# Tensor product pass: 221 destinations and 9 rounds by dense sums in place of 136 and 7, up to two pieces a slot, a ring of eight one-hots

## The chip, the cores and the metric
One Trainium2 chip, one of its cores. The metric is the device time of the whole kernel in microseconds (us), the median of the runs.

## The reference
A graph network of four layers over 6250 nodes of 128 features and 200,000 edges sorted by destination. The destinations are drawn as 6250 times the square of a uniform number, so the first nodes have far more edges than the rest. Each layer normalises x, applies a ReLU and adds what it computes to x. The second layer is the one the change touches:

```python
summand = _tensor_product(x[i], edge_attr, [w0, w1, w2, w3, w4])   # per edge, nine attributes
out = jax.ops.segment_sum(summand, j, num_segments=x.shape[0])     # by destination
return out / float(np.sqrt(NUM_NEIGHBORS))
```

The tensor product is linear in the edge's source features and in its nine attributes. So it can be done after the sum over edges: for each destination and each of the nine attributes c, sum attribute c times the source row over the edges, then multiply by a 128x128 matrix `w_mix[:, c, :]` and add over c.

## The kernel before
The pass (`tensor_pass`, line 2840) has two ways to make these nine sums per destination, and runs them side by side.

**By gathers.** The edges are cut into 49 rounds of four groups of 1024 edges, a group into eight tiles of 128. For a tile, GpSimd gathers the 128 source rows from memory (`rows`, line 3037, an indirect DMA a tile), VectorE makes the one-hots of the destinations times the attributes (`hoty`, line 3126, once a group), and TensorE multiplies the two (`sums`, line 3257). ScalarE copies the sums (`agg`, line 3069), TensorE applies the nine matrices (`mix`, line 3273) and moves the result to its nodes (`place_sums`, line 3284), and VectorE adds it to `acc`. Pairs of tiles are called slots, so a group has four; TensorE does `place_sums` and `mix` after the last sums of a group. `rows` has room for four groups, but the fifth gather of a group also waits until the sums of the group before are done (semaphore `summed`, in the listing's GpSimd block), so that GpSimd is at most about half a group ahead.

**By dense sums** (class `Dense`, line 1177). The edges are sorted, so the first `NODES` destinations own the first edges, and the first `SKIP` rounds, whose edges all belong to them, need no gathers: `R = sh.rounds - dense.SKIP`. For each of these nodes, its edges are loaded in tiles (`caps`: enough for 4.5 standard deviations above the mean number). A *visit* is one tile: VectorE makes the one-hots of the source's low and high index (`hots_of_nodes`, lines 3171, 3173 and 3176, two tiles at a time), and TensorE counts nine weighted sums over all sources into a bank (`count_visit`, line 3304). ScalarE copies each finished node into `d_sums` (line 3053). After each batch of 17 nodes TensorE multiplies with `core.h`, the features that lie on chip (`apply_batch`, 49 blocks of columns in seven *slices*, line 3313), and later mixes the batch (`mix_batch`, line 3322). Before a batch, VectorE masks its attributes (`prepare`, line 3160, one mask a node).

The pieces of this work (visits, slices, mixes) are laid over the slots by `Dense.plan`: the first 32 and last 12 slots stay free, and piece n of the others goes to slot `32 + n * room // len(pieces)`. Four empty pieces lie between a batch's last visit and its first slice. Within a slot TensorE does the sums first, then place and mix if it is a group's last slot, then the pieces. The one-hots of visits in a group are made by VectorE one group earlier, ahead of the next group's `hoty`; they go round a ring of `RING` tiles, so a pair waits until the visit `RING - 1` before its first has been counted (`dense_counted`). The banks alternate between two nodes.

If a node has more edges than its cap, or the nodes together fewer than the skipped ones, the pass is run in a second phase for the skipped rounds (`dense_stage`, line 1293, works this out from the data).

Of the kernel before, what the change touches and what calls it, by code (L numbers as in the profile page):

```python
# [40 lines left out]
RING = 12  # L41
RUN = 4
# [1134 lines left out]
class Dense:  # L1177

    NODES, BATCH, SKIP = 136, 17, 7  # L1180
    RUN, RING, SLICES, FIRST, TAIL = 2, 6, 7, 32, 12

    def __init__(self, nc, ctx, sh):
        self.sh = sh
# [48 lines left out]
    def plan(self):  # L1233

        pieces = []
        self.uses = []
        for b in range(self.batches):
            for i in range(b * self.BATCH, (b + 1) * self.BATCH):
                if b and i == b * self.BATCH + 1:  # L1240
                    pieces += [None, None]
                    pieces.append(("mix", b - 1, 0))
                    self.uses.append(("mix", b - 1))
                self.uses.append(("visit", i))
                for v in range(self.first[i], self.first[i + 1]):
                    pieces.append(("visit", i, v))
            pieces += [None] * 4
            self.uses.append(("apply", b))
            for k in range(self.SLICES):
                pieces.append(("apply", b, k))  # L1250
            pieces.append(None)
        pieces += [None] * 4
        pieces.append(("mix", self.batches - 1, 0))
        self.uses.append(("mix", self.batches - 1))
        self.use_of = {use: m for m, use in enumerate(self.uses)}
        self.groups = (self.sh.rounds - self.SKIP) * U
        self.parts = J // 2
        slots = self.groups * self.parts
        room = slots - self.FIRST - self.TAIL
        assert len(pieces) <= room  # L1260
        self.at = [[] for _ in range(slots)]
        for n, piece in enumerate(pieces):
            if piece is not None:
                self.at[self.FIRST + n * room // len(pieces)].append(piece)
        self.hots_at = [[] for _ in range(self.groups)]
        self.prep_at = [[] for _ in range(self.groups)]
        self.adds_at = [[] for _ in range(self.groups)]
        for slot, here in enumerate(self.at):
            for kind, n, k in here:
                group = slot // self.parts  # L1270
                if kind == "visit" and k % self.RUN == 0:
                    self.hots_at[group - 1].append(k)
                    for b in range(self.batches):
                        if k <= self.columns(b).start < k + self.RUN:
                            self.prep_at[group - 2].append(b)
                if kind == "mix":
                    self.adds_at[group + 1].append(n)
        self.loads_at = [[] for _ in range(self.groups)]
        for b in range(self.batches):
            after = 0  # L1280
            if b >= 2:
                after = 4 + next(g for g, here in enumerate(self.hots_at) if self.columns(b - 2).stop - self.RUN in here)
            for n in range(self.BATCH):
                while len(self.loads_at[after]) == 6:
                    after += 1
                self.loads_at[after].append(b * self.BATCH + n)
# [3462 lines left out]
```

## Time and profile before

| what | us |
|---|---|
| median of 3 runs | 5481.1 |
| lowest and highest | 5480.77, 5485.23 |
| profiled execution, its own time | 5487.23 |
| its span | 5485.0 |
| first gather of the pass starts at | 1009.20 |
| last step of the pass starts at | 2709.33 |

A group's busy time is without overlaps inside the group, so groups of one pipelined engine can add up to more than the engine's busy time. Idle time before a group is followed by what ended it.

### The profile page before, as it was taken

To read this page: it belongs to the slowest core of one execution; us is meant where nothing else is said; L and a number is where in the kernel's file an instruction comes from. 1 tells how busy PE (TensorE), PEld (TensorE's weight loads), DVE (VectorE), ACT (ScalarE), POOL (GpSimd) and SP (SyncE) were. 2 spreads that over 40 slices of the span, in tenths; PEclk is the share of its full clock that TensorE was granted. 3 is DMA by queue.
4 is the path that set the end of the run, shared out by engine and by line. 5 is a ranking of instruction groups with operands and counts; after the bars stand their busy time and mean duration, and the time that the engine had idled before them with its cause. 6 is when DMAs were issued, how large, how long until landed. Compare 5 with 4: busy or idle time off the path is not lost. (4 is left out here: it accounts for less than half of the span.)

```text
span 5485.0 us, 95779 instructions
## 1 busy us (share of the span) xinstructions
PE 4131.7 (75%) x26205; PEld 3265.5 (60%) x26205; DVE 2814.2 (51%) x8881; ACT 2319.5 (42%) x5524; POOL 3740.4 (68%) x3898
## 2 busy tenths in 40 slices
PE   3299997477877877777757777777777777669995
PEld 2166665455656666656646666666666666547664
DVE  7898665444344434443355555555555555442225
ACT  2545554212222222222256666666666666331113
POOL 0267774677777777777557777777777777467774
PEclk7599998699999999999866666666666666579998
DMA  1134443222222222222233333323233333255552
GB/s 59 44 134 156 161 168 132 69 58 57 58 58 58 60 58 58 59 57 58 47 76 79 82 83 78 87 78 86 78 81 84 79 86 79 54 189 184 180 186 70
DMA packets 356902, 494.67 MB, mean 90 GB/s; under 512 B 197909, under 2 KB 256870, under 8 KB 345606
## 3 DMA queue, kind: packets, MB, share of 16 engines
q0 software_dynamic: 122176, 253.68, 16.7%
q1 hardware_dynamic: 232046, 236.93, 13.9%
q8 instruction: 147, 2.41, 0.2%
q14 instruction: 133, 1.09, 0.1%
q10 hardware_dynamic: 2400, 0.57, 0.1%
HBM read 400.37 MB, written 90.25 MB: 89 GB/s over the span
## 5 line engine op out<-in xcount | busy, mean ns | idle before, releaser
L3534 POOL DMA_INDIRECT rows_l<-table,idx_l x1568 | 1486.1, 948 | 521.9 <-issue 445.5
L3037 POOL DMA_INDIRECT rows_l<-table,idx_l x1344 | 1274.5, 948 | 433.1 <-issue 405.7
L1664 POOL DMA_INDIRECT rows_l<-table,row_idx x896 | 868.6, 969 | 323.7 <-issue 262.6
L3811 PE MATMUL banks_l<-wrow_l,hot_l 128*128 128x136 f32 x3136 | 779.5, 425 | 270.0 <-ACT hot_l L3895 268.8
L3811 PEld LDWEIGHTS banks_l<-wrow_l,hot_l 128*128 128x128 f32 x3136 | 707.6, 320 | 371.4 <-issue 187.8
L3257 PE MATMUL ps_l<-hoty_l,rows_l 128*128 128x144 f32 x2688 | 512.1, 318 | 413.0 <-DMA rows_l<-table,idx_l 369.6
L3257 PEld LDWEIGHTS ps_l<-hoty_l,rows_l 128*128 128x128 f32 x2688 | 401.3, 202 | 675.0 <-DMA rows_l<-table,idx_l 585.5
L3069 ACT COPY agg_l<-ps_l 128x432 f32<-128x432 f32 (+1 forms) x504 | 243.9, 484 | 805.2 <-PE ps_l L3257 771.1
L3875 ACT ACTIVATE apart_l<-iota,rel_s_l 128x128 bf16<-128x128 f32 x1568 | 497.4, 387 | 10.1
L1919 PE MATMUL pa_l<-pieces_l,x_nodes 128*128 128x384 bf16 x2254 | 429.8, 328 | 1.2 <-ACT x_nodes L1713 1.2
L3273 PE MATMUL pm_l<-w_mix,agg_l 128*128 128x128 f32 x3024 | 416.8, 299 | 0.0
L3126 DVE TENSOR_TENSOR hoty_l<-p_hot_l,y_l 128x1152 f32<-128x1152 f32 x168 | 227.1, 1352 | 365.4 <-PE ps_l L3257 352.0
L1919 PE MATMUL pa_l<-pieces_l,h_nodes 128*128 128x384 bf16 x2156 | 405.8, 326 | 0.6 <-ACT h_nodes L1713 0.6
L3273 PEld LDWEIGHTS pm_l<-w_mix,agg_l 128*128 128x128 f32 x3024 | 405.6, 216 | 0.0
L3770 PE MATMUL bank_s_l<-w_edge,eT_l 128*128 128x8 f32 x1568 | 242.7, 282 | 142.2 <-ACT hotT_l L3904 100.7
L3304 PE MATMUL pd_l<-d_row_l,d_hot_l 128*128 128x441 f32 x744 | 342.2, 542 | 0.0
L3171 DVE TENSOR_TENSOR p_hot_l<-p_hot_l,d_hi_l 128x98 f32<-128x98 f32 x186 | 49.6, 267 | 565.9 <-PE pd_l L3304 565.5
L1905 PE MATMUL pc_l<-hot_key_l,hot_lo_l 128*128 128x392 bf16 (+1 forms) x1152 | 276.1, 304 | 83.8 <-DVE hot_key_l L1782 69.5
L3770 PEld LDWEIGHTS bank_s_l<-w_edge,eT_l 128*128 128x128 f32 x1568 | 229.0, 224 | 155.1 <-issue 117.0
L3934 ACT COPY sums_l<-banks_l 128x136 f32<-128x136 f32 x196 | 53.4, 273 | 597.0 <-PE banks_l L3811 597.0
L3581 DVE TENSOR_TENSOR score_l<-rows_l,score_l 128x32 f32<-128x32 f32 x196 | 43.5, 222 | 499.9 <-DMA rows_l<-table,idx_l 499.6
L1919 PEld LDWEIGHTS pa_l<-pieces_l,x_nodes 128*128 128x128 bf16 x2254 | 220.7, 99 | 131.8 <-issue 3.9
(606 smaller groups left out, 7505.0 us busy)
## 6 DMA issues: line engine op xcount, KB each, us to landing
eT_l<-in_edges_laid SPq DMA_DIRECT2D x196, 256.0 KB
rows_l<-table,idx_l POOLq DMA_INDIRECT x2912, 2.5
counts_table<-x_nodes SPq DMA_DIRECT2D x22, 1568.0 KB
x_nodes<-counts_table SPq DMA_DIRECT2D x22, 1568.0 KB
counts_table<-h_nodes SPq DMA_DIRECT2D x21, 1568.0 KB
h_nodes<-counts_table SPq DMA_DIRECT2D x21, 1568.0 KB
rows_l<-table,row_idx POOLq DMA_INDIRECT x896
table<-h_nodes SPq DMA_DIRECT2D x21, 448.0 KB
```

The source lines that it names most:

```text
L1664: pool.indirect_dma_start(out=rows[:, slot, j, :], out_offset=None, in_=table, in_offset=bass.IndirectOffsetOnAxis(ap=what[:, j:j + 1], ax ...
L1905: nc.tensor.matmul(pc[m % count_banks][:, at:at + near_keys], hot_lo[:, f % RING, :], hot_key[:, f % RING, 0:near_keys], start=(k % per == ...
L1919: last = nc.tensor.matmul(pa[n % 2][:, 0:PIECES * D], counts[n % BUFFERS][:, a, :], pieces[:, a, :, :].rearrange("p k d -> p (k d)"), star ...
L3037: pool.indirect_dma_start(out=rows[:, u, j, :], out_offset=None, in_=table, in_offset=bass.IndirectOffsetOnAxis(ap=idx[:, u, j:j + 1], axi ...
L3069: nc.scalar.copy(agg[:, s, :, first:end, :], ps[i][:, 0:(end - first) * Y * RANGE].rearrange("p (t c d) -> p c t d", c=Y, d=RANGE)).then_i ...
L3257: last = nc.tensor.matmul(ps[i][:, at:at + Y * RANGE], rows[:, u, j, :], hoty[:, s, j, :, :].rearrange("p c d -> p (c d)"), start=True, st ...
L3273: last = nc.tensor.matmul(pm[:, 0:D], agg[:, s, c, :, :].rearrange("p t d -> p (t d)"), w_mix[:, c, :], start=(c == 0), stop=(c == Y - 1))
L3304: nc.tensor.matmul(bank_of("visit", i)[:, 0:wide], d_hot[:, v % RING, :], d_row[:, v % RING, :, :].rearrange("p c a -> p (c a)"), start=(v ...
L3534: pool.indirect_dma_start(out=rows[:, u, j, :], out_offset=None, in_=table, in_offset=bass.IndirectOffsetOnAxis(ap=idx[:, u, j:j + 1], axi ...
L3770: nc.tensor.matmul(p_score[:, 2 * j:2 * j + 2, PARTS:PARTS + H], eT[:, u, j, :], w.edge[:, :], start=True, stop=True)
L3811: last = nc.tensor.matmul(p_sum[:, 0:WROW], hot[:, s, j, :], wrow[:, s, j, :], start=(j == 0), stop=(j == J - 1))
L3875: last = nc.scalar.activation(apart[:, j, :], core.iota[:, :], ACT.Abs, scale=-1.0, bias=rel_s[:, g.s, j:j + 1])
```

## The change

More destinations (221, 13 batches of 17) go by dense sums, and two more rounds of gathers are left out. The planner may put more pieces than there are slots, so that a slot holds up to two, and the one-hots of eight tiles are kept in place of six. What follows from the constants (batches, caps, semaphores of the batches, room of the tables) changes with them; no other code does.

```diff
 class Dense:
 
 
-    NODES, BATCH, SKIP = 136, 17, 7
-    RUN, RING, SLICES, FIRST, TAIL = 2, 6, 7, 32, 12
+    NODES, BATCH, SKIP = 221, 17, 9
+    RUN, RING, SLICES, FIRST, TAIL = 2, 8, 7, 32, 12
...
         room = slots - self.FIRST - self.TAIL
-        assert len(pieces) <= room
+        assert len(pieces) <= 2 * room
```

## Rows read from the trace of the kernel before

**Rows 1.** Windows: us, then each engine's busy us (xcount), PEclk, DMA share, GB/s.
```profile
1013.00:2693.00 1680.00, 1299.39 (x7670) 1037.57 (x7670) 667.30 (x1414) 408.10 (x812) 1270.55 (x1340) 0.93 0.22 58
```

**Rows 2.** Instruction groups of 1000 to 2710 us, costliest first: xcount | busy us, mean ns | idle before.
```profile
L3037 POOL DMA_INDIRECT rows_l<-table,idx_l x1344 | 1274.5, 948 | 433.1 <-issue 405.7 <-DMA idx_l<-in_src_tiles 22.4 <-PE ps_l L3257 5.0
...
L3257 PE MATMUL ps_l<-hoty_l,rows_l 128*128 128x144 f32 x2688 | 512.1, 318 | 413.0 <-DMA rows_l<-table,idx_l 369.6 <-DVE hoty_l L3126 34.1 <-issue 6.9
...
L3273 PE MATMUL pm_l<-w_mix,agg_l 128*128 128x128 f32 x3024 | 416.8, 299 | 0.0
...
L3304 PE MATMUL pd_l<-d_row_l,d_hot_l 128*128 128x441 f32 x744 | 342.2, 542 | 0.0
...
L3126 DVE TENSOR_TENSOR hoty_l<-p_hot_l,y_l 128x1152 f32<-128x1152 f32 x168 | 227.1, 1352 | 365.4 <-PE ps_l L3257 352.0 <-issue 12.9 <-DVE d_attr_l L3162 0.4
...
L3176 DVE TENSOR_TENSOR d_row_l<-p_hot_l,d_attr_l 128x882 f32<-128x882 f32 x186 | 198.4, 1066 | 0.0
...
L3053 ACT COPY d_sums_l<-pd_l 128x441 f32<-128x441 f32 x136 | 132.4, 973 | 164.1 <-PE pd_l L3304 164.1
...
L3313 PE MATMUL pd_l<-d_sums_l,h_nodes 128*128 128x153 f32 x784 | 111.8, 293 | 0.0
...
L3173 DVE TENSOR_TENSOR d_hot_l<-p_hot_l,d_lo_l 128x256 f32<-128x256 f32 x186 | 77.2, 415 | 0.0
...
L3284 PE MATMUL pw_l<-hot_place_l,msg_l 128*128 128x128 f32 x336 | 75.1, 311 | 1.8 <-DVE acc L3147 1.1 <-ACT msg_l L3078 0.7
...
L3171 DVE TENSOR_TENSOR p_hot_l<-p_hot_l,d_hi_l 128x98 f32<-128x98 f32 x186 | 49.6, 267 | 565.9 <-PE pd_l L3304 565.5
...
L3160 DVE TENSOR_SCALAR d_mask_l<-iota,d_steps_l,dense_many 128x2 f32<-128x2 f32 (+5 forms) x136 | 43.6, 321 | 5.1 <-DVE d_mask_l L3160 0.2
...
L3322 PE MATMUL pd_l<-d_agg_l,w_mix 128*128 128x17 f32 x144 | 18.4, 272 | 0.0
```

**Rows 3.** Waits of GpSimd in the pass: line <- releaser: total us, times, longest.
```profile
POOL rows_l L3037 <- PE ps_l L3257: 5.0, 14, 1.1
```

**Rows 4.** Last line of what the profile has for line 3037, the gathers.
```profile
DMA to landing us min/median/max: 2.4/2.5/3.7
```

**Rows 5.** Timeline of GpSimd: start us, us, instruction [idle before].
```profile
2170.88 0.95 POOL L3037 DMA_INDIRECT rows_l<-table,idx_l  x1 [0.31 <-issue]
...
2177.27 0.94 POOL L3037 DMA_INDIRECT rows_l<-table,idx_l  x1 [0.44 <-issue]
```

**Rows 6.** Timeline of TensorE, a visit, a slice, and late sums.
```profile
1829.38 0.90 PE L3304 MATMUL pd_l<-d_row_l,d_hot_l 128*128 128x441 f32 x2
...
1830.12 0.65 PE L3257 MATMUL ps_l<-hoty_l,rows_l 128*128 128x144 f32 x4
...
1851.91 1.99 PE L3313 MATMUL pd_l<-d_sums_l,h_nodes 128*128 128x153 f32 x14
...
1853.74 0.65 PE L3257 MATMUL ps_l<-hoty_l,rows_l 128*128 128x144 f32 x4
...
1854.23 0.38 PE L3284 MATMUL pw_l<-hot_place_l,msg_l 128*128 128x128 f32 x2
...
1856.46 2.00 PE L3313 MATMUL pd_l<-d_sums_l,h_nodes 128*128 128x153 f32 x14
...
2175.83 0.65 PE L3257 MATMUL ps_l<-hoty_l,rows_l 128*128 128x144 f32 x4
```

**Rows 7.** Timeline of TensorE at the lower clock.
```profile
2143.39 1.33 PE L3257 MATMUL ps_l<-hoty_l,rows_l 128*128 128x144 f32 x4 [1.01 <-DMA rows_l<-table,idx_l]
...
2144.51 0.63 PE L3284 MATMUL pw_l<-hot_place_l,msg_l 128*128 128x128 f32 x2
...
2148.78 1.42 PE L3257 MATMUL ps_l<-hoty_l,rows_l 128*128 128x144 f32 x8
```

**Rows 8.** Windows of 20 us ahead of two batches' slices, columns as in rows 1.
```profile
1640.00:1660.00 20.00, 13.85 (x83) 12.49 (x82) 12.11 (x33) 4.36 (x9) 15.12 (x17) 0.83 0.19 52
...
2140.00:2160.00 20.00, 15.62 (x73) 14.48 (x74) 12.06 (x33) 3.84 (x8) 15.12 (x17) 0.66 0.22 61
```

## What the change was predicted to do

> **What bounds the kernel now.** I read the windows over the pass first, then its instruction groups, the waits of GpSimd, and last the timelines of TensorE and GpSimd. The pass that the change touches runs from its first gather at 1009 us to 2708 us; between 1013 and 2693 us TensorE is busy 1299 us, VectorE 667, ScalarE 408, at a mean granted clock of 0.93 [rows 1]. GpSimd reports 1271 us of 1680, which looks like slack and is not: its 1344 gathers have 1274.5 us of duration and 433.1 us of idle time, of which 405.7 is its own issue and 22.4 the wait for the first indices. (1274.5 + 433.1 - 22.4) / 1344 = 1.254 us a gather, without a pause, 10.03 us for a group of eight [rows 2]. TensorE made it wait 14 times for 5.0 us in all [rows 3]. So the pass lasts 168 groups x 10.03 us, and TensorE's idle time ends on rows that have not landed (369.6 us in [rows 2]). The reader should see that two things matter: how many groups there are, and whether TensorE ever falls so far behind that GpSimd waits.
>
> **How far behind that is.** The second half of a group's gathers waits for the sums of the group before. A gather lands 2.5 us after issue [rows 4]. The gather at 2170.88 us is the last of a group; its rows are there at 2173.35, and the sums that wait for them start at 2175.83, late by 2.5 us. GpSimd's fifth gather from there starts at 2177.27 with 0.44 us idle where 0.30 is usual, so 0.14 us late [rows 5, 6]. Hence a lag of TensorE at a group's last sums costs nothing up to 2.5 - 0.14 = about 2.35 us, and beyond that one for one.
>
> **The change, part by part.**
> Groups: R goes from 49 - 7 to 49 - 9 rounds, so 168 groups become 160 and 64 gathers go: 64 x 1.254 = 80.3 us.
> Visits: the caps follow from the formula with n = 6250 and e = 200000: 372 tiles for 136 nodes (the trace's 744 matmuls are two each) and 536 for 221. Batches of 17 go from 8 to 13, pieces in the plan from 494 over 628 slots to 733 over 596: 0.79 a slot before, 1.23 after.
> TensorE at the full clock: sums of a slot 0.49 us (1853.74 to 1854.23), place and mix of a group 2.23 (to 1856.46), a visit 0.74 (1829.38 to 1830.12), a slice of apply 1.83 (1851.91 to 1853.74) [rows 6]. A group costs 4 x 0.49 + 2.23 = 4.2 us, plus 4.9 visits x 0.74 = 3.6: 7.8 us of 10.03. Before it was 4.2 + 3.1 x 0.74 = 6.5. It fits, and a slot with one slice (0.49 + 1.83 = 2.32 of 2.51) fits too.
> Where it does not fit is the end of each batch. After the last visit come four empty pieces (3.25 slots), then seven slices in 5.7 slots, and some slots now hold two. I count from the last sums before the slices as 10.0 (rows there at 10.0, the next last sums' rows at 20.0). Batch 4 of the plan has slice 0 in slot 3, then 1, 1, 2, 1 in the next group: 10.0 + 0.49 + 2.23 + 1.83 = 14.55 when that group's first sums start; three sums and four slices are 3 x 0.49 + 4 x 1.83 = 8.8, so the group's last sums start at 23.35, 3.35 late, 1.0 beyond the free 2.35. Batches 0, 3 to 7 and 9 to 12 come out so; 1, 2 and 8 at 21.5, 1.5 late, free. Ten batches x 1.0 = 10 us: the lower bound of the new stall.
> The clock adds to it. At the lower level (1.2 GHz) a slot's sums take 1.12 us (2143.39 to 2144.51) and place and mix 4.27 (to 2148.78) [rows 7], twice the figures above. The gap before a batch's slices is where it falls now: in 2140 to 2160 us, just after the last visit of batch 4, the clock is 0.66, so 13.6 us of the 20 at 1.2 GHz; at 1640 to 1660, ahead of batch 1's, it is 0.83, so 6.8 us [rows 8]. Today the gap is 5.1 empty slots, tomorrow 3.25, so I place one low stretch of 6.8 us per batch, about half of it over idle time and half over the last sums, place and mix: 3.4 us at half rate loses 1.7. For ten batches the stall is 2.7, for the other three 1.5 + 1.7 - 2.35 = 0.9: 27 + 3 = 30 us. Bounds: 10 us (no loss), and 45 us (6.8 us all over work, 3.4 lost: 10 x 4.4 + 3 x 2.55 = 52, less what ends inside idle slots). I take 30, as one row shows a stretch of 6.8 us and the other twice that. The 5.0 us of today's waits lie in part at the tail and stay; I set off 2.
> The Trainium skill ("TensorE: Matmul & The Clock Gate", section "What's actually happening") says that the slow clock is the default and activity releases it. By that rule a denser plan should see fewer slow stretches, and the sum would be 10 us of stall, 5410 us; rows 8 show the slow stretches just where work is missing, which agrees, but the gap stays in the plan.
> VectorE: a pair of one-hots is (198.4 + 77.2 + 49.6) / 186 = 1.75 us, 186 pairs become 268: +143 us on 667, and 85 more masks x 0.32 = +27 [rows 2]; 837 of 1604 us. The cost would be a late hoty. With eight slots a pair waits for the visit seven before it, 5.7 slots, so the last pair of a group can be begun at the group's third slot; pair and hoty (1.35) take 3.1 us, TensorE needs 0.49 + 2.23 + 0.74 = 3.5 from there even when behind. Covered, by 0.4 us; if it were not, each group could lose up to the difference. The mask work of a batch (5.5 us) falls in the gap, where VectorE has no pairs. From nothing to 0.4 x 85 full groups = 34 us; I take nothing.
> ScalarE: 85 more copies x 0.97 = 83 us on 408 [rows 2], each followed by a whole node of visits before its bank is needed: nothing.
> SyncE: 170 more small loads, in bursts of six nodes a group as before: nothing.
> The dense stage and five more semaphores: rows of 221 for 136; 158 more columns cost 0.15 us (128x98 against 128x256 [rows 2]), so 20 instructions add under 2 us; I take 1.
> Sum: -80.3 + 30 - 2 + 1 = -51 us. The profiled execution took 5487.2 us (span 5485.0), 6 above the median of 5481.1; from the median the forecast is 5430 us.
>
> **The rivals.**
> A, the stretches at half clock vanish: stall 10, 5410 us. For it: the slices themselves ran at 1.83 us, that is at the full clock, and the gap gets shorter [rows 6]; against it: a gap remains. 17%.
> B, TensorE becomes the bound. By busy time a group costs (512.1 + 416.8 + 75.1) / 168 = 5.98 us, a visit 342.2 / 372 = 0.92, a batch (111.8 + 18.4) / 8 = 16.3: 160 x 5.98 + 536 x 0.92 + 13 x 16.3 = 1662 us against GpSimd's 1604: +58, so 5481 - 80 + 58 = 5459 us. Against it: these durations overlap (before, they sum to 1477 where the engine is busy 1299). It is also where late one-hots would show. 16%.
> C, the slower one: the clock stays low from the gap through the slices. Then the last sums of the slice group start at 10 + 1.12 + 4.27 + 3.66 + 3 x 1.12 + 4 x 3.66 = 37.05, a stall of 14.7 us in ten batches and about 11 in three, 180 us: 5580 us. It decides once each batch stalls by 80.3 / 13 = 6.2 us, that is with some 10 us of work at half clock per batch. The 13.6 us of 2140 to 2160 speak for it; that the slices after such a gap ran at 1.83 us, and the last sums 2.5 us late with only 0.14 us of wait, speaks against [rows 5, 6]. 5%.
> D, VectorE holds GpSimd: 85 more masks x 0.32 = 27 us on the gathers, 5457 us. Against it: in 1640 to 1660 VectorE is busy 12.11 us with a batch's masks, and GpSimd's 15.12 us is its mean over the pass [rows 1, 8]. "SBUF — State Buffer" of the Trainium skill ("Who interferes with whom") has such instructions and GpSimd's descriptor writing exclude each other; these rows do not show it. 2%.
> E, the change doesn't take effect: if the 221 nodes held fewer than the 9 x 4096 = 36864 skipped edges, or a node more than its cap, the pass would run twice (some +1600 us). The reference's inputs give 37774 edges, and the fullest node stays 34 below its cap, so I give it nothing; 2% is left for a gain eaten up to no change.
>
> **How the numbers follow.** The likeliest case has 58%, alone 5415 to 5447 us. With A from 5404 and B to 5462 the range holds some 85%. Faster by over 0.2% (11 us, about what a measurement here can tell): 58 + 17 + 16 + 2 = 93%; within it 2%; slower 5%.
>
> **What would show it.** 1280 gathers at 1.25 us each; GpSimd's wait for the sums up from 5 to about 33 us, in some dozen places, just after slices; longest 2 to 4 us; mean clock at or above 0.93; TensorE waiting for hoty only once. The forecast is wrong if GpSimd's waits spread over all groups (TensorE or VectorE behind everywhere), if TensorE waits for d_hot or d_row, or if the gathers' own pitch moves.

## The result, and the profile after

The changed kernel takes 5445.2 us (median of 6 runs, 5440.6 to 5454.1), the kernel before beside it 5481.8 (6 runs). The ratio is 0.9934, 95% interval 0.9924 to 0.9944: 36.6 us less. The forecast was 5430 us, 51 less.

The stretch of the pass between 1013 us and its last gathers, columns as in [rows 1]:

```profile
1013.00:2653.00 1640.00, 1399.90 (x8286) 1113.97 (x8286) 811.63 (x1743) 467.88 (x869) 1206.55 (x1276) 0.95 0.23 58
```

From the first gather to the last it is 1644.5 us where the kernel before has 1684.2: 39.7 us less. That is all that the two profiled executions differ by (5487.2 and 5447.3 us, each some us off its median). TensorE is busy 85% of it in place of 77%, and its mean granted clock is 0.95 in place of 0.93. The groups that answer to [rows 2]:

```profile
L3037 POOL DMA_INDIRECT rows_l<-table,idx_l x1280 | 1210.7, 946 | 457.5 <-issue 383.9 <-PE ps_l L3257 50.7 <-DMA idx_l<-in_src_tiles 22.8
L3304 PE MATMUL pd_l<-d_row_l,d_hot_l 128*128 128x441 f32 x1072 | 475.9, 540 | 10.3 <-DVE acc L3184 6.6 <-issue 3.7
L3257 PE MATMUL ps_l<-hoty_l,rows_l 128*128 128x144 f32 x2560 | 465.2, 308 | 224.5 <-DMA rows_l<-table,idx_l 184.3 <-DVE hoty_l L3126 34.5 <-issue 3.6
...
L3176 DVE TENSOR_TENSOR d_row_l<-p_hot_l,d_attr_l 128x882 f32<-128x882 f32 x268 | 286.0, 1067 | 0.0
...
L3313 PE MATMUL pd_l<-d_sums_l,h_nodes 128*128 128x153 f32 x1274 | 185.9, 300 | 0.0
```

The counts are those of the plan: 1280 gathers, 1072 = 2 x 536 matmuls of visits, 268 pairs, 1274 = 13 x 98 of the slices. 64 gathers went; what came is GpSimd's wait for TensorE's sums. The waits of the pass (total us, times, longest) show it, and two of TensorE's for VectorE's adds, of which the kernel before has 1.1 us [rows 2] and nothing:

```profile
POOL rows_l L3037 <- PE ps_l L3257: 50.7, 36, 5.0
...
PE pw_l L3284 <- DVE acc L3147: 38.8, 33, 2.4
...
PE pd_l L3304 <- DVE acc L3184: 6.6, 2, 3.7
```

Each of these 36 waits holds the usual 0.30 us of idle time before a gather. Counted over the timeline, as idle time beyond 0.30 us before those gathers that had more than 0.4, GpSimd lost 45.0 us at 25 gathers, where the kernel before lost 1.2 us at three. (Two of the 25, of 1.28 us each, come right behind another wait, and the profile names nothing that ended them.) So the gain is 64 gathers at 1.25 us, less 44. Three quarters of the 45.0 us are at ten places of 2.3 to 4.7 us. By place, 37.2 us lie in the groups of a batch's slices or right behind them, and 7.8 us at places where TensorE has done only visits and the mix of a batch. The largest, after batch 4's visits, on TensorE:

```profile
1773.44 0.76 PE L3257 MATMUL ps_l<-hoty_l,rows_l 128*128 128x144 f32 x4 [0.90 <-DMA rows_l<-table,idx_l]
1775.93 0.76 PE L3257 MATMUL ps_l<-hoty_l,rows_l 128*128 128x144 f32 x4 [1.73 <-DMA rows_l<-table,idx_l]
1779.14 1.33 PE L3257 MATMUL ps_l<-hoty_l,rows_l 128*128 128x144 f32 x4 [2.45 <-DMA rows_l<-table,idx_l]
1780.26 0.63 PE L3284 MATMUL pw_l<-hot_place_l,msg_l 128*128 128x128 f32 x2
1780.69 4.05 PE L3273 MATMUL pm_l<-w_mix,agg_l 128*128 128x128 f32 x18
1784.53 2.35 PE L3313 MATMUL pd_l<-d_sums_l,h_nodes 128*128 128x153 f32 x14
...
1791.85 3.83 PE L3313 MATMUL pd_l<-d_sums_l,h_nodes 128*128 128x153 f32 x28
1795.51 0.65 PE L3257 MATMUL ps_l<-hoty_l,rows_l 128*128 128x144 f32 x4
```

and on GpSimd:

```profile
1796.95 0.94 POOL L3037 DMA_INDIRECT rows_l<-table,idx_l  x1 [4.98 <-PE ps_l L3257]
```

The window around it, columns as in [rows 1]:

```profile
1780.00:1800.00 20.00, 20.00 (x142) 20.00 (x142) 8.46 (x17) 2.37 (x6) 11.67 (x13) 0.87 0.21 46
```

Read it from the top. In the gap TensorE idles for 0.90, 1.73 and 2.45 us between sums; then the sums take 1.12 us (1779.14 to 1780.26) and place and mix 4.27 (to 1784.53), both about twice the figures at the full clock (0.49 and 2.23), and the first slice 2.19 in place of 1.83. The mean clock of 0.87 says the same: 5.2 of these 20 us were at 1.2 GHz. Two slices stand in one slot (x28), one after the other. The group's last sums start at 1795.51, and the gather that waits for them starts 1.44 us later, the same 1.44 as 2175.83 to 2177.27 in [rows 5, 6].

A place of the other kind, behind the mix of batch 9, on TensorE, VectorE and GpSimd:

```profile
2335.38 1.84 PE L3304 MATMUL pd_l<-d_row_l,d_hot_l 128*128 128x441 f32 x2 [3.69 <-DVE acc L3184]
2337.01 1.17 PE L3257 MATMUL ps_l<-hoty_l,rows_l 128*128 128x144 f32 x4
```

```profile
2331.73 0.27 DVE L3171 TENSOR_TENSOR p_hot_l<-p_hot_l,d_hi_l 128x98 f32<-128x98 f32 x1 [8.94 <-PE pd_l L3304]
...
2333.22 1.35 DVE L3126 TENSOR_TENSOR hoty_l<-p_hot_l,y_l 128x1152 f32<-128x1152 f32 x1
...
2335.08 0.17 DVE L3184 TENSOR_TENSOR acc<-acc,pd_l 128x17 f32<-128x17 f32 x1
```

```profile
2338.96 0.94 POOL L3037 DMA_INDIRECT rows_l<-table,idx_l  x1 [4.33 <-PE ps_l L3257]
```

Here a visit waits 3.69 us for the bank that the batch's mix used. VectorE's add of the batch (line 3184) frees that bank, and it stands behind a pair of one-hots and a hoty.

### The profile page after: what moved, and what is told of

The parts are those of the page before. It is cut to its first block and busy times, and to the rows that moved or that the text cites. A ratio compares the mean times of both kernels' runs of the same rounds, so it can differ in the third digit from the quotient of the medians.

```text
span 5444.9 us, 98623 instructions
## 1 busy us (share of the span) xinstructions
PE 4237.4 (78%) x26825; PEld 3345.5 (61%) x26825; DVE 2958.2 (54%) x9211; ACT 2379.6 (44%) x5582; POOL 3671.3 (67%) x3834
## 5 line engine op out<-in xcount | busy, mean ns | idle before, releaser
L3534 POOL DMA_INDIRECT rows_l<-table,idx_l x1568 | 1484.1, 947 | 522.0 <-issue 442.5
L3037 POOL DMA_INDIRECT rows_l<-table,idx_l x1280 | 1210.7, 946 | 457.5 <-issue 383.9
L3257 PEld LDWEIGHTS ps_l<-hoty_l,rows_l 128*128 128x128 f32 x2560 | 385.8, 198 | 468.3 <-DMA rows_l<-table,idx_l 338.8
L3257 PE MATMUL ps_l<-hoty_l,rows_l 128*128 128x144 f32 x2560 | 465.2, 308 | 224.5 <-DMA rows_l<-table,idx_l 184.3
L3304 PE MATMUL pd_l<-d_row_l,d_hot_l 128*128 128x441 f32 x1072 | 475.9, 540 | 10.3 <-DVE acc L3184 6.6
L3273 PE MATMUL pm_l<-w_mix,agg_l 128*128 128x128 f32 x2880 | 381.1, 291 | 0.0
L3273 PEld LDWEIGHTS pm_l<-w_mix,agg_l 128*128 128x128 f32 x2880 | 368.3, 208 | 0.1
L3053 ACT COPY d_sums_l<-pd_l 128x441 f32<-128x441 f32 x221 | 217.6, 986 | 316.1 <-PE pd_l L3304 313.3
L3171 DVE TENSOR_TENSOR p_hot_l<-p_hot_l,d_hi_l 128x98 f32<-128x98 f32 x268 | 71.4, 267 | 480.8 <-PE pd_l L3304 475.1
```

What stands on the lines that cost most here:

```text
L3037: pool.indirect_dma_start(out=rows[:, u, j, :], out_offset=None, in_=table, in_offset=bass.IndirectOffsetOnAxis(ap=idx[:, u, j:j + 1], axi ...
L3257: last = nc.tensor.matmul(ps[i][:, at:at + Y * RANGE], rows[:, u, j, :], hoty[:, s, j, :, :].rearrange("p c d -> p (c d)"), start=True, st ...
L3273: last = nc.tensor.matmul(pm[:, 0:D], agg[:, s, c, :, :].rearrange("p t d -> p (t d)"), w_mix[:, c, :], start=(c == 0), stop=(c == Y - 1))
L3304: nc.tensor.matmul(bank_of("visit", i)[:, 0:wide], d_hot[:, v % RING, :], d_row[:, v % RING, :, :].rearrange("p c a -> p (c a)"), start=(v ...
L3534: pool.indirect_dma_start(out=rows[:, u, j, :], out_offset=None, in_=table, in_offset=bass.IndirectOffsetOnAxis(ap=idx[:, u, j:j + 1], axi ...
```

## The experiments

In all of them "the changed kernel" is the one of the result. The kernel before was run beside each on the same chip; its medians were 5481.8, 5481.7 and, for the last two runs, 5487.9 us, so those two are compared by their distance from it.

**The half group wait taken away.** Two lines and the count of one event on GpSimd; the wait for a free buffer of rows stays.

```diff
-                            if j == J // 2:
-                                pool.wait_ge(summed[(u - 1) % U], START + t + (1 if u else 0))
-                                pool.sem_inc(paced, 1)
```

> Of the changed kernel only GpSimd's wait in the middle of a group (for the sums of the group before) is left out; the four buffers of rows still protect the data. Theory 1 (TensorE is late only after the slices of a batch, and the gathers wait because they may be half a group ahead and no more): GpSimd's waits of 45 us vanish, 5400 us, at most 5405. Rival 2 (TensorE has too much to do everywhere): the lag only grows until four groups of rows are used up, 5430 us or more. Rival 3 (VectorE's late adds are what costs): no change, 5440 to 5450.

Measured: 5399.4 us, ratio 0.985 [0.9835, 0.9865]. The row of the gathers (lines are three lower here):

```profile
L3034 POOL DMA_INDIRECT rows_l<-table,idx_l x1280 | 1211.1, 946 | 412.6 <-issue 389.8 <-DMA idx_l<-in_src_tiles 22.9
```

No wait for TensorE is left, and the time is 45.8 us under the changed kernel's, which is the 45.0 us of the timeline. TensorE had time enough over the pass; it was late locally, and GpSimd had no room to run ahead. It is the time that theory 1 expected; rivals 2 and 3 fall. Of theory 1 this run shows the half group; it does not show where TensorE is late. The time is 82.4 us under the kernel before.

**Fourteen slices.**

```diff
-    RUN, RING, SLICES, FIRST, TAIL = 2, 8, 7, 32, 12
+    RUN, RING, SLICES, FIRST, TAIL = 2, 8, 14, 32, 12
```

> The changed kernel with the multiplication of a batch cut into 14 slices of 3 or 4 blocks in place of 7 slices of 7, so that the same work is spread over some 10 slots in place of 5.7; the other pieces move closer, 1.38 a slot. Theory 1: waits of GpSimd fall from 45 to 10 to 20 us, 5412 to 5422 us. Rival 2 (too much work everywhere): 5440 or more, as the work is the same. Rival 3 (VectorE): more pairs in a group, so more waits for its adds, 5450 or more.

Measured: 5478.9 us, ratio 0.999 [0.9981, 0.9999]. Theory 1 missed by 57 us; rival 3 and rival 2 both allow it. The waits:

```profile
PE pw_l L3284 <- DVE acc L3147: 144.0, 71, 2.7
...
POOL rows_l L3037 <- PE ps_l L3257: 86.6, 61, 3.7
```

The wait of `place_sums` for VectorE's add of a group (line 3147) is nearly four times that of the changed kernel. One of them, first TensorE:

```profile
1256.17 0.90 PE L3304 MATMUL pd_l<-d_row_l,d_hot_l 128*128 128x441 f32 x2
1256.91 0.65 PE L3257 MATMUL ps_l<-hoty_l,rows_l 128*128 128x144 f32 x4
1260.30 0.46 PE L3284 MATMUL pw_l<-hot_place_l,msg_l 128*128 128x128 f32 x2 [2.73 <-DVE acc L3147]
```

then VectorE:

```profile
1257.11 0.27 DVE L3171 TENSOR_TENSOR p_hot_l<-p_hot_l,d_hi_l 128x98 f32<-128x98 f32 x1 [0.40 <-PE pd_l L3304]
...
1258.61 1.35 DVE L3126 TENSOR_TENSOR hoty_l<-p_hot_l,y_l 128x1152 f32<-128x1152 f32 x1
1259.87 0.28 DVE L3147 TENSOR_TENSOR acc<-acc,pw_l 128x128 f32 x1
```

The visit that starts at 1256.17 frees a place of the ring; only then can VectorE make the last pair (1257.11), then hoty (1258.61), then the add (1259.87), and TensorE's place needs that add because both use one bank. It comes 3.4 us after the sums in place of 0.5.

**Fourteen slices and the add ahead of the pairs.**

```diff
                     for b in dense.adds_at[g.index]:
                         add_nodes(b, g, w)
+                    add(g.near(-3), w)
...
                     if nxt:
                         scale_hots(nxt, w)
-                    add(g.near(-3), w)
```

> The run with fourteen slices, and VectorE's add (line 3147) ahead of the pairs of its turn. The fourteen slices took 5479 us with 144 us of TensorE's waits for that add. Theory 1b (the denser visits made the add late, by the ring of eight, and that undid the spreading): with the add ahead the waits for it fall under 15 us, GpSimd's from 86 to 25 us or less, 5410 to 5425 us. Rival 2 (TensorE has simply too much to do once 5.5 pieces a group come): 5460 or more.

Measured: 5407.0 us, ratio 0.9864 [0.9849, 0.9879]; 3 us under the expected band. TensorE no longer waits for the add of a group at all, and GpSimd's row is

```profile
POOL rows_l L3037 <- PE ps_l L3257: 11.6, 22, 2.7
```

So spreading the slices does remove the lateness, and what undid it in the run before was the order of VectorE's turn. Rival 2 falls: the work on TensorE is the same in both, and the time differs by 72 us.

**The same add moved in the changed kernel alone.** The diff is the one above, with seven slices.

> The changed kernel with VectorE's add of a group's result (line 3147) moved ahead of the masks and one-hot pairs of its turn. Theory 1: TensorE's 38.8 us of waits for these adds fall to under 5 us, but they lie where the gathers have room, so the time goes down by 0 to 6 us, 5439 to 5445. Rival 3 (VectorE's late adds are what costs): 5405 to 5430.

Measured: 5443.9 us, ratio 0.9929 [0.9915, 0.9942], against 0.9934 for the changed kernel: no difference that can be told. The 38.8 us of waits are gone and GpSimd's are 47.9 us. The place waits in the changed kernel lie in full groups where TensorE's lag stays under the free 2.35 us.

**Fourteen slices without the half group wait.**

> Fourteen slices without GpSimd's half group wait, the late adds left as they are. If late adds only matter through the half group that GpSimd may be ahead: 5400 to 5406 us, GpSimd's waits under 5. If they make TensorE the slower of the two over the pass: 5420 or more.

Measured: 5400.3 us, ratio 0.985 [0.9835, 0.9865], GpSimd's waits 0.6 us in all, although TensorE still waits 142.1 us for the add. Idle time of 142 us on TensorE costs nothing once GpSimd may run ahead. With seven slices and no half group wait the time was 5399.4; these two are the fastest runs and can't be told apart.

**The kernel before without the half group wait.**

> The kernel before with GpSimd's half group wait left out. There GpSimd lost 1.2 us beyond its usual 0.3 at three places, so every theory that holds the wait harmless before expects 5478 to 5482 us, no change; if the wait itself costs (the semaphore and the event in each of 168 groups), up to 8 us less.

Measured: 5480.1 us, ratio 0.9996 [0.9987, 1.0005]. The wait costs nothing by itself; it began to cost with the change. This run also prices the gathers without any wait: 5480.1 - 5399.4 = 80.7 us for the 64. Its gathers have a pitch of 1.251 us (1680.0 us from the first to the last of 1344), as those of the changed kernel without the wait.

**The gap filled.** In the empty slots ahead of a batch's slices, but not in the last slot of a group, each matmul of the sums is done four times.

```diff
+                    if q < PAIRS - 1 and in_gap(g.index * PAIRS + q):
+                        for _ in range(3):
+                            nc.tensor.matmul(ps[i][:, at:at + Y * RANGE], rows[:, u, j, :],
+                                             hoty[:, s, j, :, :].rearrange("p c d -> p (c d)"), start=True, stop=True)
                     last = nc.tensor.matmul(ps[i][:, at:at + Y * RANGE], rows[:, u, j, :],
```

> The changed kernel, and in the empty slots ahead of each batch's slices (not the last slot of a group) every matmul of the sums is done four times in place of once, the same result written again. It adds work for TensorE in idle time alone. Theory 1 with the clock as a part of it (1.7 us of each stall): the stretch at 1.2 GHz ahead of the slices goes, GpSimd's waits fall from 45 to about 25 us, 5425 us. If the clock has no part: 5445 us or slightly above.

Measured: 5422.7 us, ratio 0.9891 [0.9876, 0.9906]: 22.5 us less than the changed kernel with more work on TensorE. The same batch as above, on TensorE and then on GpSimd:

```profile
1775.90 2.17 PE L3281 MATMUL pm_l<-w_mix,agg_l 128*128 128x128 f32 x18
1777.91 2.00 PE L3321 MATMUL pd_l<-d_sums_l,h_nodes 128*128 128x153 f32 x14
...
1784.87 3.83 PE L3321 MATMUL pd_l<-d_sums_l,h_nodes 128*128 128x153 f32 x28
1788.53 0.65 PE L3265 MATMUL ps_l<-hoty_l,rows_l 128*128 128x144 f32 x4
```

```profile
1789.97 0.94 POOL L3037 DMA_INDIRECT rows_l<-table,idx_l  x1 [1.37 <-PE ps_l L3265]
```

```profile
1760.00:1780.00 20.00, 18.49 (x129) 15.92 (x130) 11.96 (x30) 5.88 (x11) 15.28 (x16) 1.00 0.20 54
```

The mix takes 2.0 us in place of 3.84, and the gather is 1.07 us late in place of 4.68. The clock stays at 1.00 over the gap and the mix. So the clock's share of the 45 us is about half: 22.5 us by the medians, 22.9 by the waits. By the timeline 22.1 us of waits remain at 18 gathers. In the groups of the slices they are 14.0 us (37.2 before the filling), in each of ten batches one of 1.06 to 1.46 us: the 1.0 us at the full clock that the prediction had worked out. Behind visits and mixes they are 8.0 us (7.8 before): the filling, which lies ahead of the slices, leaves these in sum as they were.

**Two of seven blocks a slice.** The loop over a slice's blocks skips all but its first and last, so five of seven blocks are left out of the sum over sources.

```diff
                 for a in range(first, end):
+                    if first < a < end - 1:
+                        continue
```

> The changed kernel with two of the seven blocks of each slice multiplied and five left out, so part of the sum over sources is missing; visits, pairs, copies, loads and the half group wait stay. Theory 1: without the long slices nothing is late, GpSimd's waits fall from 45 to under 5 us, 5400 to 5405. If visits and VectorE have a share of their own, it stays: 5410 or more.

Measured: 5416.6 us, ratio 0.9879 [0.9864, 0.9894]. That is 28.6 us less than the changed kernel and 17 more than without the wait: theory 1 alone missed. 12.1 us of waits are left at 7 gathers. 8.8 us of them, at five, lie behind three visits that waited 3.2 to 3.7 us for VectorE's add of a batch (line 3184), one of them at 2310.23 us, again behind a pair and a hoty. The other 3.3 us lie behind a batch's mix and a visit that ran at twice their time. The missing work costs clock: the mean granted clock is 0.93 in 1013 to 2620 us, where the changed kernel has 0.95 over its pass.

**The add of a batch in the same turn,** if the mix lies in a group's first two slots, with seven full slices, and with two of seven blocks.

```diff
-                    self.adds_at[group + 1].append(n)
+                    self.adds_at[group + (slot % self.parts > 1)].append(n)
```

> The changed kernel, with VectorE's add of a batch (line 3184) done at the start of its turn of the same group where the mix lies in that group's first two slots, not a turn later. A second cause (a visit in the group of the mix waits for the bank that this add frees, and the add waits behind a pair and a hoty): TensorE's two waits of 3.7 and 2.9 us for it go, and with them GpSimd's of 4.0, 1.3 and 1.6 us after batches 9 to 11: 5437 to 5441 us. If it has no part, 5445.

> Two of the seven blocks of each slice as before, five left out, and the batch's add in the same turn. That run took 5417 us with 12 us of GpSimd's waits that the long slices can't explain. If the late add of the batch is the second cause, GpSimd's waits fall below 5 us, 5403 to 5410 us; if visits and one-hots are, it stays at 5417.

Measured: 5446.4 us, ratio 0.9923 [0.9909, 0.9936], and 5416.8 us, ratio 0.987 [0.9855, 0.9885]. TensorE's waits for the add of a batch are gone in both. The medians look unchanged, but the kernel before is 6 us slower on this chip. By the distance from it, the run with full slices gains 41.5 us where the changed kernel gains 36.6, and the one with two blocks 71.1 where the run above gains 65.2. GpSimd's waits agree: 40.8 us in place of 45.0, and 6.2 in place of 12.1. The intervals of the ratios overlap in both pairs, so the waits show this gain and the times alone do not.

It is the difference of a gain and a loss. With full slices the place after batch 9 lost 1.0 + 1.3 us where it had lost 4.0 + 1.3, and the 1.6 us after batch 10 are gone. But a new wait of 3.4 us came at 1625.57, where three pairs, a hoty and the group's add all stood behind the mix and TensorE's place waited 5.17 us (to 1614.39); the waits for the add of a group rose from 38.8 to 56.2 us.

The run with two blocks and the late add is 17 us above the one without the half group wait. In the profiled executions its gathers take 12.8 us longer from the first to the last (1612.7 and 1599.9), which is its 12.1 us of waits. The rest lies outside the gathers of this pass, and its cause stays open.

## Why the prediction was right, and where it was off

- **The gathers.** Forecast 80.3 us; measured 80.7, changed kernel against kernel before, both without the half group wait. Right. The pitch of 1.254 us was read from an execution that was itself 6 us above its median; the kernel before without the wait has 1.251, as the changed one, so this 0.003 us is not an effect of the change.
- **TensorE is late mostly after the slices, and the limit is the half group.** Right, by three runs: the wait taken away returns all of it (5399), slices spread return most (5407), and the kernel before does not feel the wait (5480). The prediction had it only after the slices; 7.8 of the 45.0 us lie elsewhere.
- **The size of the stall: 30 us forecast, 45.0 measured,** just the upper bound. This is the term that was mis-sized, and it makes the difference between 51 and 37 us. The run with the gap filled splits it by the prediction's own parts:

| part of the stall | forecast, us | measured, us |
|---|---|---|
| slices, at the full clock | 10 | 14.0 |
| slices, what the lower clock adds | 20 | 23.2 |
| behind a batch's mix and visits | not in the sum | 7.8 |

- **The slices at the full clock.** The plan was read rightly: with the gap filled, all ten of the batches named as late show a wait of 1.06 to 1.46 us, and of the three named as free two show none and one 0.74. What was missed are mostly these 0.7 us and second waits of 0.6 and 1.3 us in two batches.
- **The clock.** The stretch of 6.8 us a batch was right in size, as 1780 to 1800 us show (5.2 us, with 1.6 more just ahead). It lay more over work than the half that was assumed. In batch 4 the last sums, the place and the mix lost 0.63 + 2.04 us and the first slice 0.36: 3.0 us, close to the bound of 3.4, where 1.7 had been taken. Over the thirteen batches it comes to 23 in place of 20, as others lost less. Since both choices were guesses between two bounds, that the total is so near is in part luck.
- **The part not in the sum:** a visit waits for the bank of a batch's mix, and the add that frees it stands behind a pair and a hoty on VectorE. After batch 9 this goes with 5.3 us of waits, of which 2.3 stay when the add comes earlier; after batch 10 with 1.6, which go. It is the largest of the three misses, and the prediction had named no wait of this kind.
- **VectorE at nothing.** The time was nearly right, the reason was not: the deadline was taken to be the next group's sums, with 0.4 us to spare. The nearer one is the add that place waits for right after a group's last sums, and it was missed by 1.2 us in 33 groups. It lay under the free 2.35 us of lag (moving the add changed nothing) and cost nothing by luck of density: at 1.38 pieces a slot in place of 1.23 it cost 72 us (5478.9 against 5407.0).
- **ScalarE, SyncE, the dense stage, the semaphores:** nothing of the 36.6 us needs them, and GpSimd's waits name none.
- **The signs.** The gathers kept their pitch, TensorE waited for hoty once (34.5 us, at the start) and never for `d_hot` or `d_row`, and the clock rose to 0.95. GpSimd's waits are 50.7 us in 36 places where 33 us in some dozen were expected, the longest 5.0 us where 2 to 4 were.
- **The rivals.** A (5410, no slow stretch) did not come: the stretches stayed. The run with the gap filled is nearly its kernel, and takes 5423. The rule of the Trainium skill behind it ("TensorE: Matmul & The Clock Gate", section "What's actually happening"), that activity releases the slow clock, agrees with that run, where added matmuls alone bring the clock to 1.00. B falls: in the run without the wait TensorE does all its work in 5399 us. C needed 6.2 us a batch and slices at the lower clock; the mean was 45.0 / 13 = 3.5 us, the largest single wait 4.7, and the slices behind the first ran at 1.83 us (1787.21 to 1789.04). D falls: gathers have a mean of 946 ns after, 948 before [rows 2], with 62% more masks, and after, the 60 gathers that ran beside masks have 942 ns, the others 944. "SBUF — State Buffer" of the Trainium skill ("Who interferes with whom") says that instructions of the masks' kind can lock GpSimd out of a shared port; this trace shows nothing of it. E falls with the count of 1280 gathers.

## What to carry to other kernels

When work is moved to an engine that has idle time, ask not only whether it fits per group but how late the engine may be at the one instruction that others wait for, and compare that with the longest burst in the plan. Here 85% busy was no limit, and 2.35 us of allowed lag was. When a ring or an order decides, look for the first reader of each late result, not the last.

## What was not expected of the hardware

- TensorE's clock fell to the lower level although matmuls kept coming: in the gap it idled 0.90, 1.73 and 2.45 us between sums of about 0.5 us each, and the next sums (1.12 us), place and mix (4.27 us) took about twice their time at the full clock (0.49 and 2.23).
- Work that produces nothing made the kernel faster by 22.5 us (5445.2 to 5422.7), by keeping the clock at 1.00 ahead of the slices.
